# Reordering the prologue of a fused adaLN block: who permutes the scale rows, and where the unpacks and the last modulation product stand

## The chip, the cores and the metric

One core of a Trainium2 chip runs the whole computation in one launch. The metric is device time in microseconds (us), the median over runs of the same kernel.

## The reference, cut to what matters

The block has an attention-like half (a gated scan over time) and a feed-forward half whose weights come as 4-bit words. A vector of conditions gives six modulation rows for each of the four batches.

```python
mod = (silu(c) @ wmod).reshape(4, 6, 1, -1)
sa, ca, ga, sb, cb, gb = (mod[:, i] for i in range(6))
...                                    # ga and gb: sign kept, at least 0.25 in size
h  = layernorm(x) * (1 + ca) + sa      # x: 4 x 2048 x 512
g  = sigmoid(h @ gate_w.T + gate_b)
ug = h * g
d_eff = d + (mean_t(ug) @ d_lr_u @ d_lr_v) / 4
s  = scan over t: s = tanh(a) * s + b * ug
x  = x + ga * (c * s + d_eff * ug)
h  = layernorm(x) * (1 + cb) + sb
gate, up = split(h @ dequant(gate_up).T)   # 2 x 1408 channels
y  = (silu(gate) * up) @ dequant(down).T
x  = x + gb * y / rms(y)
```

A 4-bit weight has a scale for every output and every group of 128 inputs; the scales of gate_up are 4 rows of 2816 half-precision numbers, those of down 11 rows of 512.

## The kernel before, in words

The 8192 tokens are cut into 16 tiles of 512, four to a batch. The scan of a batch needs the mean over all its tokens, so the gated half runs one batch (four tiles, m) ahead of the feed-forward half. The prologue does this for the first four tiles, and also loads and unpacks all weights; then a loop of 16 steps, each of 11 chunks of 128 hidden channels, does the feed-forward half of tile n beside the gated half of tile n + 4. Matrix products are exact to about single precision by splitting operands into a rounded part and a remainder, so that every evacuation of that kind is a copy on ScalarE and a subtraction on VectorE or GpSimd.

Nothing is scheduled by a tool. The list PROLOGUE (from line 248) names work items in order; every engine, and SP's DMA queue, walks the same list and does its own part of each item, waiting on semaphores. The order of the list is thus the order in each queue. An instruction that waits holds up everything behind it on its engine. The items that matter here:

- "stat" and "anorm": row statistics of a tile on VectorE (L882, L887), the small rstd steps on GpSimd (L492 to L500), the normalization on ScalarE (L622). "xT" transposes a tile on TensorE (L1238), "xblk" modulates it on ScalarE (L640) and "split" makes its two parts (L648 on ScalarE, L986 on VectorE).
- "gw": the gate weights are transposed on TensorE (L1356), copied by ScalarE (L747), and VectorE makes their remainder (L1050).
- "unpack" (groups 0 to 3 are gate_up words, 4 to 6 down words): eight shifts on VectorE (L1072) and one mask (L1076). A group's unpack waits until TensorE has transposed all units of the group ahead of it, since all use one buffer.
- "dq": one unit. TensorE transposes four blocks of nibbles (L1378). A gate_up unit (0 to 23) is then copied by ScalarE (L742). A down unit (24 to 34) is multiplied by its scales on VectorE (L1086), copied on ScalarE (L738), and GpSimd makes its remainder (L536). Two banks are used in turn.
- "mod", "modrow", "modT": a modulation product on TensorE (L1339), its evacuation on ScalarE (L725), and its transposition (L1346, L730). The rows CB and SB are written in a scattered order.
- "gate" and "tanh": the gate's products on TensorE (L1251, L1256), tanh on ScalarE (L658), the gating on VectorE (L895); SP then stores the block (L348).
- "scan", "sum", "deff", "tail": the scan of the first tile on VectorE (L929 to L942), the mean (L901), the low-rank product (L1266) and its small vectors, then scan_mul on ScalarE (L665) and the tail on VectorE (L949).
- "yT", "rstdp", "normp", "fix", "hT2": the transposition back (L1274), the addition to x with its statistics (L958, L965, L971), rstd on GpSimd (L508 to L516), the normalization on ScalarE (L630, scattered writing), the fixing of gb on VectorE (L1027 to L1033), and the transposition and modulation that give the first input of the main loop (L1282, L675, L683, L978). The main loop's first product is L1303.

GpSimd permutes the gate_up scale rows as part of the item ("unpack", 0):

```python
pool.wait_ge(S_["gs_in"], 16)
nc.gpsimd.tensor_copy(gsperm[:, :].rearrange("g (o j w) -> g o w j", j=8, w=WPG),
                      gsrow[:, :].rearrange("g (o w j) -> g o w j", j=8, w=WPG)
                      ).then_inc(S_["gs_perm"], 1)
```

TensorE needs the result only at the item "gs" (L1365), after the first two modulation rows.

## Time and profile before

| what | us |
|---|---|
| median of 3 runs (lowest, highest) | 1587.68 (1585.37, 1588.11) |
| profiled execution | 1590.0 |
| its span, first to last instruction | 1588.2 |
| TensorE busy | 1481.6 |
| VectorE busy | 1271.4 |
| ScalarE busy | 852.6 |
| GpSimd busy | 744.9 |
| first product of the main loop starts at | 172.70 |

The profiled execution is one of its own; its time stands beside its span, and the difference lies around the first and last instruction. Lines of the trace give the start of a group of instructions in us from the span's start, its duration, the engine (PE is TensorE, PEld its weight loads, DVE VectorE, ACT ScalarE, POOL GpSimd, SPq the issuing of DMAs on SyncE), the line of the kernel, what is written and read, how many instructions, and in brackets how long the engine was idle just before and what ended that. The chain of waits follows back from the last instruction what each step waited for. The granted clock is given as a share of 2.4 GHz, so 0.50 is 1.2 GHz.

### The profile page before, as it was taken

To read this page: it belongs to the slowest core of one execution; us is meant where nothing else is said; L and a number is where in the kernel's file an instruction comes from. 1 tells how busy PE (TensorE), PEld (TensorE's weight loads), DVE (VectorE), ACT (ScalarE), POOL (GpSimd) and SP (SyncE) were. 2 spreads that over 40 slices of the span, in tenths; PEclk is the share of its full clock that TensorE was granted. 3 is DMA by queue.
4 is the path that set the end of the run, shared out by engine and by line. 5 is a ranking of instruction groups with operands and counts; after the bars stand their busy time and mean duration, and the time that the engine had idled before them with its cause. 6 is when DMAs were issued, how large, how long until landed. Compare 5 with 4: busy or idle time off the path is not lost.

```text
span 1588.2 us, 22103 instructions
## 1 busy us (share of the span) xinstructions
PE 1481.6 (93%) x6738; PEld 1170.0 (74%) x6738; DVE 1271.4 (80%) x2017; ACT 852.6 (54%) x1416; POOL 744.9 (47%) x791
## 2 busy tenths in 40 slices
PE   3886799999999999999999999999999999999997
PEld 2554578888877788888877888888877776777775
DVE  6558777979798897979788897979787887979674
ACT  2662646474655656474655656474655445454542
POOL 3022234546444354546444454546444554545354
PEclk7996899999999999999999999999999999999999
DMA  6353131304022231304122231304122122211110
GB/s 152 129 157 106 60 106 54 126 21 141 33 91 95 67 120 52 134 21 137 37 88 99 67 120 53 134 21 138 35 90 71 60 73 60 74 60 66 41 54 27
DMA packets 79263, 129.87 MB, mean 82 GB/s; under 512 B 15772, under 2 KB 17692, under 8 KB 79144
## 3 DMA queue, kind: packets, MB, share of 16 engines
q1 hardware_dynamic: 79144, 128.45, 24.8%
q8 instruction: 54, 0.88, 0.2%
q14 instruction: 65, 0.53, 0.1%
HBM read 78.08 MB, written 50.34 MB: 81 GB/s over the span
## 4 chain that ended last, share of the span: by engine, by line
PE 74%; DVE 11%; issue 8%; ACT 4%; POOL 2%; DMA 1%; SPq 0%; DVEq 0%; POOLq 0%; ACTq 0%
PE y_ps L1316 8%; PE y_ps L1318 8%; PE y_ps L1317 8%; PE bank L1251 6%; PE gate_ps L1303 6%; PE bank L1303 6%; PE up_ps L1303 6%; PE bank L1304 5%; PE gate_ps L1304 5%; PE up_ps L1304 5%; PE bank L1256 3%; DVE gate_sum L999 2%; DVE up_sum L999 2%; PE bank L1274 2%; PE bank L1282 2%
## 5 line engine op out<-in xcount | busy, mean ns | idle before, releaser
L542 POOL TENSOR_TENSOR up_sum<-up_sum,gate_sum 128x512 f32<-128x512 f32 x176 | 286.8, 1629 | 350.5 <-ACT gate_sum L695 350.5
L549 POOL TENSOR_TENSOR h<-up_sum,h 128x512 fp32r<-128x512 f32 x176 | 229.4, 1303 | 144.8 <-ACT h L701 144.8
L1316 PE MATMUL y_ps<-dn_w,h 128*128 128x512 f32 x704 | 276.9, 393 | 3.2 <-POOL h L549 1.2
L1318 PE MATMUL y_ps<-dn_w,h 128*128 128x512 f32 x704 | 276.4, 393 | 0.0
L1317 PE MATMUL y_ps<-dn_w,h 128*128 128x512 f32 x704 | 276.3, 393 | 0.0
L695 ACT ACTIVATE gate_sum<-gate_sum 128x512 f32<-128x512 f32 x176 | 110.8, 630 | 293.9 <-DVE gate_sum L999 292.8
L1303 PE MATMUL bank<-ffn_x,gu_w 128*128 128x512 f32 x469 | 192.1, 410 | 7.0 <-DVE gate_sum L999 6.4
L1303 PE MATMUL gate_ps<-ffn_x,gu_w 128*128 128x512 f32 x470 | 193.0, 411 | 5.8 <-DVE gate_sum L999 4.8
L1303 PE MATMUL up_ps<-ffn_x,gu_w 128*128 128x512 f32 x469 | 192.2, 410 | 5.7 <-DVE gate_sum L999 5.1
L701 ACT ACTIVATE h<-up_sum 128x512 fp32r<-128x512 f32 x176 | 111.2, 632 | 157.5 <-POOL up_sum L542 157.2
L999 DVE SCALAR_TENSOR_TENSOR gate_sum<-up_ps,gu_scale,gate_sum 128x512 f32<-128x512 f32 x176 | 131.3, 746 | 69.4 <-PE up_ps L1304 69.3
L999 DVE SCALAR_TENSOR_TENSOR gate_sum<-bank,gu_scale,gate_sum 128x512 f32<-128x512 f32 x176 | 131.3, 746 | 68.3 <-PE bank L1304 68.2
L1304 PE MATMUL gate_ps<-ffn_x,gu_w 128*128 128x512 f32 x470 | 184.7, 393 | 0.0
L1304 PE MATMUL bank<-ffn_x,gu_w 128*128 128x512 f32 x469 | 184.2, 393 | 0.0
L1304 PE MATMUL up_ps<-ffn_x,gu_w 128*128 128x512 f32 x469 | 184.1, 392 | 0.0
L999 DVE SCALAR_TENSOR_TENSOR gate_sum<-gate_ps,gu_scale,gate_sum 128x512 f32<-128x512 f32 x176 | 131.3, 746 | 63.4 <-PE gate_ps L1304 63.2
L1316 PEld LDWEIGHTS y_ps<-dn_w,h 128*128 128x128 f32 x704 | 132.8, 189 | 37.9 <-DVE rows L1008 7.1
L1317 PEld LDWEIGHTS y_ps<-dn_w,h 128*128 128x128 f32 x704 | 132.8, 189 | 28.8
L1318 PEld LDWEIGHTS y_ps<-dn_w,h 128*128 128x128 f32 x704 | 133.0, 189 | 28.4
L999 DVE SCALAR_TENSOR_TENSOR up_sum<-bank,gu_scale,up_sum 128x512 f32<-128x512 f32 x176 | 130.4, 741 | 0.1
L999 DVE SCALAR_TENSOR_TENSOR up_sum<-gate_ps,gu_scale,up_sum 128x512 f32<-128x512 f32 x176 | 130.4, 741 | 0.1
L999 DVE SCALAR_TENSOR_TENSOR up_sum<-up_ps,gu_scale,up_sum 128x512 f32<-128x512 f32 x176 | 130.4, 741 | 0.0
(141 smaller groups left out, 2789.2 us busy)
## 6 DMA issues: line engine op xcount, KB each, us to landing
rows<-in_L_attn_u_dram SPq DMA_DIRECT2D x64, 256.0 KB, 4.1
ug_scratch<-ugo SPq DMA_DIRECT2D x64, 256.0 KB, 2.4
chan_p<-ug_scratch SPq DMA_DIRECT2D x64, 256.0 KB, 3.0
xb<-in_L_attn_u_dram SPq DMA_DIRECT2D x64, 256.0 KB, 3.6
xnew_scratch<-xb SPq DMA_DIRECT2D x64, 256.0 KB, 2.0
xb<-xnew_scratch SPq DMA_DIRECT2D x32, 256.0 KB, 4.7
fin<-xnew_scratch SPq DMA_DIRECT2D x32, 256.0 KB, 5.2
out_dram<-xb SPq DMA_DIRECT2D x32, 256.0 KB, 2.0
```

Source lines behind the costliest of these rows:

```text
L542: nc.gpsimd.tensor_tensor(Tu[:, q % 2, :], Tu[:, q % 2, :], Tg[:, q % 2, :], ALU.mult).then_inc(S_["h_ok"], 1)
L549: nc.gpsimd.tensor_tensor(H2[:, q % 2, :], Tu[:, q % 2, :], H1[:, q % 2, :].bitcast(F32), ALU.subtract).then_inc(S_["h2_ok"], 1)
L695: nc.scalar.activation(Tg[:, q % 2, :], Tg[:, q % 2, :], ACT.Silu).then_inc(S_["silu_ok"], 1)
L701: nc.scalar.activation(H1[:, q % 2, :], Tu[:, q % 2, :], ACT.Copy).then_inc(S_["h1_ok"], 1)
L999: nc.vector.scalar_tensor_tensor(out=t, in0=turn[group(q, kind, k) % 3][:, :], scalar=gsc[:, blk, k:k + 1], in1=t, op0=ALU.mult, op1=ALU.a ...
L1251: nc.tensor.matmul(dst[:, :], w[:, k, P * e:P * (e + 1)], h_hi[:, k, :], start=(k == 0 and w is WG1), stop=False)
L1256: ins = nc.tensor.matmul(dst[:, :], WG1[:, k, P * e:P * (e + 1)], h_lo[:, k, :], start=False, stop=(k == DC - 1))
L1303: nc.tensor.matmul(dst[:, :], W[:, k, col:col + P], X1[:, k, :], start=True, stop=False)
L1304: nc.tensor.matmul(dst[:, :], W[:, k, col:col + P], X2[:, k, :], start=False, stop=True).then_inc(S_["grp_mm"], 1)
L1316: nc.tensor.matmul(yps[s][:, :], H1[:, q % 2, rows_], V1[:, i, :], start=(i == 0), stop=False)
L1317: nc.tensor.matmul(yps[s][:, :], H1[:, q % 2, rows_], V2[:, i, :], start=False, stop=False)
L1318: nc.tensor.matmul(yps[s][:, :], H2[:, q % 2, rows_], V1[:, i, :], start=False, stop=(i == NCH - 1)).then_inc(S_["d_mm"], 1)
```

## The change

All of it is in the prologue; the main loop is untouched, and no computation is added or removed.

- The permutation of the scale rows becomes an item of its own, ("perm", 0), done by ScalarE as an ACTIVATE with Copy, behind the transposes of the first tile. SP loads the scale rows and the gate weights ahead of the eight loads of gate_up words.
- The gate weights' items come ahead of the first unpack and the first six units.
- The unpacks of groups 3 to 6 each move ahead: the unpack of group 3 from the start of m = 1 to the end of m = 0, of group 4 from the start of m = 2 to the end of m = 1, of group 5 from the start of m = 3 into m = 2 (ahead of its third gate), of group 6 from behind the scan's tail into m = 3 (ahead of its second gate).
- Units move with them: m = 2 does down units 24 to 29 (before: 24 to 27), m = 3 does 30 to 34 (before: 28 to 31), and none are left behind y (before: 32 to 34).
- The last modulation product, ("mod", 5), goes from behind the transposes of y to right behind the low-rank product; its evacuation goes behind the scan's tail.
- Statistics and normalization of the fifth tile go from within m = 3 to behind the sum, in two halves, and ahead of the transposes of y.

```diff
--- before.py
+++ after.py
@@ -245,25 +245,28 @@
         def gated_block(m, e, fill=()):
             return [("gate", m, e)] + list(fill) + [("tanh", m, e)]
 
-        PROLOGUE = stats(0) + normed(0) + [("xT", 0, c_) for c_ in range(DC)] + unpack(0) + dq_of(0, 0, 6)
-        PROLOGUE += [("gw", k) for k in range(DC)] + unpack(1) + modulation(0) + dq_of(1, 0, 4) + [("modT", 0)]
-        PROLOGUE += modulation(1) + dq_of(1, 4, 6) + unpack(2) + [("modT", 1)]
+        PROLOGUE = stats(0) + normed(0) + [("xT", 0, c_) for c_ in range(DC)] + [("perm", 0)]
+        PROLOGUE += [("gw", k) for k in range(DC)] + unpack(0) + dq_of(0, 0, 6) + unpack(1) + modulation(0)
+        PROLOGUE += dq_of(1, 0, 4) + [("modT", 0)] + modulation(1) + dq_of(1, 4, 6) + unpack(2) + [("modT", 1)]
         PROLOGUE += [x for x in transposed(0) if x[0] != "xT"] + [("gs", 0), ("vec", 0)]
         for m in range(TPB):
             if m:
                 PROLOGUE += transposed(m) + modulation(m + 1)
-                PROLOGUE += unpack(m + 2) + gated_block(m, 0) + [("modT", m + 1)]
+            PROLOGUE += gated_block(m, 0) + ([("modT", m + 1)] if m else [])
+            if m < 2:
+                PROLOGUE += dq_of(m + 2, 0, 2) + gated_block(m, 1) + stats(m + 1) + dq_of(m + 2, 2, 4)
+                PROLOGUE += gated_block(m, 2) + normed(m + 1) + dq_of(m + 2, 4, 6) + unpack(m + 3) + gated_block(m, 3)
+            elif m == 2:
+                PROLOGUE += dq_of(4, 0, 2) + gated_block(m, 1) + stats(m + 1) + dq_of(4, 2, 4) + unpack(5)
+                PROLOGUE += gated_block(m, 2) + normed(m + 1) + dq_of(5, 0, 2) + gated_block(m, 3)
             else:
-                PROLOGUE += gated_block(m, 0) + dq_of(2, 0, 2)
-            PROLOGUE += gated_block(m, 1) + stats(m + 1) + dq_of(m + 2, *((0, 2) if m else (2, 4)))
-            PROLOGUE += [("scan", 0), ("scan", 1)] if m == TPB - 1 else []
-            PROLOGUE += gated_block(m, 2) + normed(m + 1) + dq_of(m + 2, *((2, 4) if m else (4, 6)))
-            PROLOGUE += ([("scan", 2)] if m == TPB - 1 else []) + gated_block(m, 3)
-            PROLOGUE += dq_of(m + 2, 4, 6) if m else []
-        PROLOGUE += [("scan", 3), ("sum", 0), ("deff", 0)] + [("tail", e) for e in range(DC)] + unpack(TPB + 2)
-        PROLOGUE += [("yT", 0), ("yT", 1), ("rstdp", 0), ("yT", 2), ("yT", 3), ("rstdp", 1)] + modulation(5)
-        PROLOGUE += dq_of(TPB + 2, 0, 4) + [("fix", 5), ("normp", 0), ("normp", 1)]
-        PROLOGUE += [("hT2", c_) for c_ in range(DC)]
+                PROLOGUE += dq_of(5, 2, 4) + unpack(6) + gated_block(m, 1) + dq_of(6, 0, 2)
+                PROLOGUE += [("scan", 0), ("scan", 1)] + gated_block(m, 2) + dq_of(6, 2, 3) + [("scan", 2)]
+                PROLOGUE += gated_block(m, 3) + [("scan", 3)]
+        PROLOGUE += [("sum", 0), ("stat", TPB, 0), ("deff", 0), ("mod", 5)] + [("tail", e) for e in range(DC)]
+        PROLOGUE += [("stat", TPB, 1), ("modrow", 5)] + normed(TPB)
+        PROLOGUE += [("yT", 0), ("yT", 1), ("rstdp", 0), ("yT", 2), ("yT", 3), ("rstdp", 1)]
+        PROLOGUE += [("fix", 5), ("normp", 0), ("normp", 1)] + [("hT2", c_) for c_ in range(DC)]
 
         def freed(eng, piece, m, r, bt):
 
@@ -328,11 +331,11 @@
             sp.dma_start(crow, cond).then_inc(S_["cond_in"], 16)
             for s in range(NSUB):
                 load_x_attn(0, s)
+            sp.dma_start(gsrow[:, :], gu_scales).then_inc(S_["gs_in"], 16)
+            sp.dma_start(gwr[:, :, :], gate_w.rearrange("(c p) d -> p c d", p=P)).then_inc(S_["gw_in"], 16)
             gsrc = gu_packed.rearrange("(c w j) k -> j w c k", w=WPG, j=8)
             for j in range(8):
                 sp.dma_start(gpk[WPG * j:WPG * (j + 1), :, :], gsrc[j]).then_inc(S_["gpk_in"], 16)
-            sp.dma_start(gsrow[:, :], gu_scales).then_inc(S_["gs_in"], 16)
-            sp.dma_start(gwr[:, :, :], gate_w.rearrange("(c p) d -> p c d", p=P)).then_inc(S_["gw_in"], 16)
             with nc.allow_non_contiguous_dma(reason="small vectors by channel"):
                 for i, v in enumerate((a, b, c, d, gate_b)):
                     sp.dma_start(vec[:, i, :], v.rearrange("(c p) -> p c", p=P)).then_inc(S_["vec_in"], 16)
@@ -553,11 +556,6 @@
                 kind, q = item[0], item[1]
                 if kind == "stat":
                     rstd_a(q, 2 * item[2], 2 * item[2] + 2)
-                if kind == "unpack" and q == 0:
-                    pool.wait_ge(S_["gs_in"], 16)
-                    nc.gpsimd.tensor_copy(gsperm[:, :].rearrange("g (o j w) -> g o w j", j=8, w=WPG),
-                                          gsrow[:, :].rearrange("g (o w j) -> g o w j", j=8, w=WPG)
-                                          ).then_inc(S_["gs_perm"], 1)
                 if kind == "dq" and q >= NGU:
                     dq_low(q - NGU)
                 if kind == "rstdp":
@@ -768,6 +766,11 @@
                     act.wait_ge(S_["vec_in"], 80)
                     nc.scalar.activation(aa[:, :], vec[:, 0, :], ACT.Tanh).then_inc(S_["vec_tanh"], 1)
                     nc.scalar.activation(gbh[:, :], vec[:, 4, :], ACT.Copy, scale=0.5).then_inc(S_["vec_tanh"], 1)
+                elif kind == "perm":
+                    act.wait_ge(S_["gs_in"], 16)
+                    nc.scalar.activation(gsperm[:, :].rearrange("g (o j w) -> g o w j", j=8, w=WPG),
+                                         gsrow[:, :].rearrange("g (o w j) -> g o w j", j=8, w=WPG),
+                                         ACT.Copy).then_inc(S_["gs_perm"], 1)
                 elif kind == "gs":
                     scales_by_channel()
                 elif kind == "normp":
```

## Rows read from the trace of the kernel before

**Rows 1.** The page: TensorE's busy time, share of the span, instructions.
```profile
PE 1481.6 (93%) x6738; PEld 1170.0 (74%) x6738; DVE 1271.4 (80%) x2017; ACT 852.6 (54%) x1416; POOL 744.9 (47%) x791
```

**Rows 2.** The chain of waits in order of time, 0 to 300 us (start, us, what).
```profile
12.68 13.86 DVE nib L1072 x8
...
37.04 3.61 PE gate_ps L1339 x8
...
164.45 4.34 ACT y_out L630 x4
...
172.70 0.43 PE gate_ps L1303
```

**Rows 3.** Windows of VectorE (us, busy and count, clock, DMA share, GB/s).
```profile
14.50:24.80 10.30, 10.30 (x1) 0.66 0.80 182
...
24.82:26.53 1.71, 1.71 (x7) 0.50 1.05 391
```

**Rows 4.** The timeline, GpSimd's permuting copy (start us, us, engine, line, instruction).
```profile
12.90 11.92 POOL L558 COPY gu_scale_perm<-gu_scale_rows 4x2816 f16<-4x2816 f16 x1 [3.39 <-DMA gu_scale_rows<-_ffn_gate_up_scales_dram]
```

**Rows 5.** Two lines of ScalarE by source (ns: least, median, most).
```profile
L725 ACT ACTIVATE xb<-gate_ps x5: 587/588/1078, 40.7 to 118.7; 4x512 f32<-4x512 f32 x5
...
L742 ACT ACTIVATE gu_w<-y_ps x12: 356/592/602, 29.4 to 90.1; 128x512 fp32r<-128x512 f16 x8, 128x256 fp32r<-128x256 f16 x4
```

**Rows 6.** The timeline of the start, all engines.
```profile
9.54 1.52 ACT L622 ACTIVATE rows<-rows,rsA 128x512 f32<-128x512 f32 x2 [1.02 <-POOL rsA L500]
...
28.25 0.61 PE L1378 MATMUL up_ps<-ident,nib 128*128 128x128 f16 x4 [14.10 <-DVE nib L1076]
...
32.62 0.60 ACT L747 ACTIVATE gate_hi<-gate_ps 128x512 fp32r<-128x512 f32 x1 [0.26 <-PE gate_ps L1356]
...
36.31 0.68 DVE L1050 TENSOR_TENSOR gate_w<-bank,gate_hi 128x512 fp32r<-128x512 f32 x1
...
36.91 2.10 DVE L1072 TENSOR_SCALAR nib<-gu_words 128x352 int32<-128x352 int32 x8
...
39.04 1.63 DVE L1076 TENSOR_SCALAR nib<-nib 128x2816 int32<-128x2816 int32 x1
```

**Rows 7.** Windows of TensorE, at the start; its granted clock stands behind the count.
```profile
12.00:14.00 2.00, 2.00 (x11) 1.00 1.03 356
...
34.00:36.00 2.00, 1.51 (x8) 0.79 0.00 0
```

**Rows 8.** The timeline, TensorE's last modulation product.
```profile
155.12 4.86 PE L1339 MATMUL gate_ps<-wm,cT 128*4 128x512 f32 x8
```

**Rows 9.** The timeline of VectorE and TensorE, m = 0 and m = 1.
```profile
69.11 0.69 DVE L895 SCALAR_TENSOR_TENSOR ugo<-xb,chan_p 128x512 f32<-128x512 f32 x1 [4.22 <-ACT xb L658]
...
88.73 0.40 PE L1378 MATMUL up_ps<-ident,nib 128*128 128x128 f16 x4 [1.94 <-ACT gu_w L742]
...
89.77 0.69 DVE L895 SCALAR_TENSOR_TENSOR ugo<-xb,chan_a 128x512 f32<-128x512 f32 x1 [4.59 <-ACT xb L658]
```

**Rows 10.** The timeline of VectorE, m = 2.
```profile
109.38 0.88 DVE L895 SCALAR_TENSOR_TENSOR ugo<-xb,chan_p 128x512 f32<-128x512 f32 x1 [1.28 <-ACT xb L658]
```

**Rows 11.** GpSimd's remainders and VectorE's scans by source line (ns: least, median, most).
```profile
L536 POOL TENSOR_TENSOR dn_w<-raw,dn_w x11: 1263/1287/2197, 108.4 to 164.6; 128x512 fp32r<-128x512 f32 x11
...
L932 DVE TENSOR_TENSOR_SCAN y_out<-vecs,y_out,chan_p x4: 1283/1786/2386, 130.5 to 141.4; 128x511 f32<-128x511 f32 x4
```

**Rows 12.** The timeline of VectorE, m = 3.
```profile
125.67 0.69 DVE L895 SCALAR_TENSOR_TENSOR ugo<-xb,chan_a 128x512 f32<-128x512 f32 x1 [2.58 <-ACT xb L658]
...
129.11 0.69 DVE L1086 TENSOR_TENSOR raw<-up_ps,dn_scales 128x512 f32<-128x512 f16 x1
```

**Rows 13.** The timeline of the prologue's end.
```profile
143.13 1.84 PE L1266 MATMUL bank<-lru,umean 128*128 128x4 f32 x8 [7.92 <-DVE umean L901]
...
151.80 0.68 DVE L958 TENSOR_TENSOR xb<-bank,xb 128x512 f32<-128x512 f32 x1
...
159.38 0.20 POOL L516 TENSOR_TENSOR rsP<-rsP 128x2 f32<-128x2 f32 x1
```

## Prediction

> **What bounds the kernel now.** I read the page's busy times first, then the chain of waits in order of time, then the timeline of the stage that the change touches, engine by engine. TensorE is busy for 93% of the span [rows 1], and the time it is not lies mostly ahead of the main loop. In the chain [rows 2] the main loop's first projection starts at 172.70; everything ahead of it is the prologue, and the whole change lies there. The loop behind it keeps its order, so I count the change as what that 172.70 becomes and let it reach the end unshortened.
>
> Three things set the 172.70. The first is the first unpack: its eight shifts take 13.86 us [rows 2], but the same eight take 2.10 later [rows 6]. The windows of VectorE [rows 3] show why: one single shift fills 14.50 to 24.80, and the other seven that are counted from 24.82 take 1.71 together. What ran beside it and ended at 24.82 is GpSimd's permuting copy, 12.90 + 11.92 [rows 4]. The second is the long last phase of gating (m = 3), where VectorE carries scans, statistics and down words. The third is the end, where ScalarE's four normalizations start only at 164.45 [rows 2], behind the last modulation product [rows 8] and the last three down units.
>
> **The change, part by part.** All times are of the one profiled execution: 1590.0 us, 1.8 more than its span and 2.3 above the median of 1587.68. I work out differences there and take them off the median.
>
> *Start.* The permutation goes to ScalarE, behind its second pair of normalizations (9.54 + 1.52 = 11.06 [rows 6]). No row shows a 4x2816 operation there. Of the five 4x512 rows of modulation, the plain ones take 0.59 and the slowest, with the same scattered writing, 1.08 [rows 5]; a plain evacuation of 256 elements takes 0.36 and one of 512 0.59, 0.9 ns an element. So 2816 elements cost 2.7 us if plain; 5.4 at the scattered pace, 1.9 ns; and 11.9 if ScalarE is no faster than GpSimd [rows 4]. I take 5.4, as its writing is that of the scattered row: done at 16.5.
> The Trainium skill (ScalarE: Activation LUTs, What ACT_TABLE_LOAD costs) gives 186 ns plus 0.833 ns an element for an ACTIVATE of whatever function, from which I estimate 2.5 us; the plain evacuations agree (0.9), the scattered row does not (1.9). By it the sum would be 1.3 us better, since TensorE's transposes then come last.
> The gate weights now go ahead of the first words. From ScalarE's first copy of them to VectorE's last remainder takes 4.4 us (32.62 to 36.99 [rows 6]); with both first transposes waiting ready and all at the low clock I take 4.6: 21.1. Their load is 1 MB; at 356 GB/s [rows 7] the words that it overtakes land 2.9 later, 15.6 instead of 12.68. VectorE's gate work up to 21.1 covers that; without cover it costs 2.9. The scale rows, 22 KB, land before 11. The small vectors and the two modulation loads keep their places in SP's queue behind all of this.
> Then the first unpack without GpSimd beside it: 2.10 + 1.63 + 0.03 [rows 6], to 24.9. The six units of words, and with them TensorE, take 3.3 until the next work issues (28.25 to 31.5, the first of these in [rows 6]): the first modulation product starts at 28.2 instead of 37.04 [rows 2]. There the clock matters. The granted clock lay at 1.2 GHz up to within the slice 34 to 36 [rows 7], so the old product ran in 3.61 at 2.4 GHz. The new one comes with TensorE idle between gate weights and words. I give it the 4.86 of the last product, part at either level [rows 8]; ends 3.6 and, all low, 7.2. It ends at 33.1 instead of 40.65. The second unpack, 28.4 to 32.2, is beside it. **Start: -7.6**, ends -5.2 (all low) and -9.8 (fast, plain permutation).
>
> *m = 0.* The fourth unpack, 3.73, comes ahead of the last gated block, in VectorE's idle 4.22 there [rows 9]. GpSimd's small rstd steps fall beside it, and an instruction of VectorE can hold one: 0 to 1.6 (the longest of them). As most are shorter, **+0.5.** Without the idle it would cost 3.7.
>
> *m = 1.* That unpack leaves the start of this phase, and the next one goes into the idle 4.59 [rows 9]. The last two units of words no longer stand behind the fourth gate, where TensorE waited 1.94 for ScalarE [rows 9]; transposes of the next rows can follow the normalization. **-1.5**, ends 0 and -1.9.
>
> *m = 2.* Two down units more, and the down words' next unpack (2.7, by size from [rows 6]) directly ahead of the third gated block, which had 1.28 idle before it [rows 10]. So that block is 1.4 later, and behind it come its two units, ScalarE's copies of them and the fourth tanh. The next modulation product stands between this and the next gate and covers a part: **+1.1**, ends 0 and +3.6.
> The end +3.6 is the standstill of the start again: GpSimd's two remainders (1.26 each at the least [rows 11]) now lie beside that unpack, and at the start a shift stood for a whole GpSimd instruction [rows 3, 4]. That would add 2.5. The scans, which have remainders beside some of them, spread from 1.28 to 2.39 [rows 11], 1.1 at the most.
> The Trainium skill (SBUF — State Buffer, Who interferes with whom) says that the first of a two-port VectorE operation and a GpSimd one to issue holds the shared port pair for its whole instruction. By it both moved unpacks get the 2.5, and the sum would be the one of the first rival below; the scans' rows bear it out only in part.
>
> *m = 3.* The unpack that was hidden here leaves. In VectorE's 2.58 idle ahead of the second gated block [rows 12] now stand two units (0.7 each) and the last unpack (2.0 by size): 0.8 over. Behind it the statistics of the next tile leave (from that block's end, 126.36, to 129.11, 2.8 [rows 12]), and of four units three stay, -0.7. Bare sum -2.7; with remainders beside the unpack 2.5 worse. **-2.0**, ends -3.4 (one remainder less beside the third scan) and -0.2.
>
> *End.* The first half of the moved statistics (1.4) lies in VectorE's wait for the low-rank product, 1.84 [rows 13]; the second half in its wait for the first transposed y; the four normalizations (3.0, twice the pair of [rows 6]) in ScalarE's wait for the first y rows. If those covers go, 1.4 to 3.0 comes back. The last product now stands between the low-rank one (ends 144.97 [rows 13]) and the first y: at 4.86 to 7.2 it ends at 149.8 to 152.2, I take 5.8: 150.8, plus 1.1 of transposes 151.9. The first addition stood at 151.80 [rows 13] behind the unpack that has left: no change. The four rounds end in GpSimd's last rstd step at 159.58 [rows 13], also unchanged. But the normalizations no longer wait until 164.45 for product, units and copies; two are done by then, two follow (1.08 each, from 4.34 for four [rows 2]) to 161.8, where it was 168.8. The four fixing steps of gb come ahead of the first remainder of x, as before. **-6.9**, ends -5.5 and -7.9.
>
> *Queues.* SP: the scale loads for down units stand earlier, each ahead of a store of gated rows, but each waits for a unit that VectorE does before that store's block: 0, and up to a unit's 0.7 if one is late. GpSimd: two remainders now stand ahead of the rstd chain of the fourth tile; their units come a whole gate before its statistics, so 0; 2.5 if they came together.
>
> **Sum:** -7.6 + 0.5 - 1.5 + 1.1 - 2.0 - 6.9 = -16.4, so 1571.3. All best ends together are -23.0, all worst -5.7.
>
> **Rivals.** *The unpacks are held.* Both moved down unpacks are held by two remainders each: m = 2 is +3.6 and m = 3 -0.2, sum -12.1, 1575.6. For it stands the start [rows 3, 4]; against it the scans [rows 11], and that GpSimd may be done first. *The permutation is as slow as on GpSimd*, 11.9: the start gains 1.1, sum -9.9, 1577.8. The scattered row [rows 5] speaks against it. *It was not the copy.* If the loads that ran beside it had held the shift, the first unpack stays slow and the start gains perhaps 1.5: 1577.4. Against it: 391 GB/s still flowed while seven shifts took 1.71 [rows 3]. *Slower:* the permutation sits ahead of gate weights, words and every product, so each microsecond over 5.4 is lost; from 21.8 us (7.7 ns an element) the change loses. At 30 us it gives +8.2, 1595.9. No row comes near; GpSimd's copy is 4.2 ns an element. *Better:* high clock, plain permutation and no holding: about -20.7, 1567.
>
> **How the numbers follow.** Forecast 0.62; unpacks held 0.16; slow permutation 0.06; not the copy 0.03; better 0.08; slower 0.02; and 0.03 that the main loop's first step waits for something that does not move along and the gain shrinks to within 0.2%, which is 3.2 us and about what a measurement of this kernel can tell from nothing. The range goes from the better case with 1 us to spare, 1566, to the slow cases' 1578. Only the slower case and the shrunken one lie on the other side: faster 0.95, same 0.03, slower 0.02.
>
> **What would show it.** Right: no shift over 0.5 us in the first unpack, the permutation on ScalarE at 5 to 6 us, first product near 28, first projection near 156. Third gated block of m = 2 later behind its unpack, the last product directly behind the low-rank one, normalizations of the first tile ending about 2.2 us behind GpSimd's rstd. Wrong: a permutation of 10 us or more, a long shift that remains, gates at 1.2 GHz in m = 2 and 3, or a first projection at 156 with a total that does not follow.

## The result, and the profile after

Over 18 runs of each kernel the median is 1583.72 us after (1581.91 to 1588.85) and 1590.20 before; the ratio is 0.9966, 95% interval 0.9958 to 0.9974: 5.4 us less (4.1 to 6.7); the two medians themselves are 6.5 apart. The forecast was 1571.3, range 1566 to 1578, against a before of 1587.68 (three runs). The direction came out, the size did not: about a third of the gain came. The profiled execution after spans 1581.3 us, 6.9 less than that of before.

The page after: TensorE's work is what it was [rows 1], 4.6 us less busy.

```profile
PE 1477.0 (93%) x6738; PEld 1165.8 (74%) x6738; DVE 1258.8 (80%) x2017; ACT 865.0 (55%) x1417; POOL 736.0 (47%) x790
```

To see where the time went I cut the prologue at six events: the start of the first gate product of m = 0, 1, 2 and 3, the mean of u, and the main loop's first product (its start in the timeline, 172.35 in before; the chain of the prediction puts it at 172.70). The windows view of before, a line for each of the five stretches between them (us, length, then busy time and count of PE, PEld, DVE, ACT and POOL, granted clock, DMA share, GB/s):

```profile
51.04:73.92 22.88, 20.48 (x95) 12.94 (x95) 10.99 (x28) 16.21 (x30) 2.84 (x8) 0.93 0.34 119
73.92:96.33 22.41, 20.38 (x99) 13.93 (x98) 12.94 (x36) 13.81 (x24) 2.93 (x8) 0.92 0.44 150
96.33:118.61 22.28, 18.97 (x93) 12.26 (x92) 13.04 (x32) 13.52 (x22) 8.33 (x12) 1.00 0.52 149
118.61:142.82 24.21, 14.72 (x69) 11.06 (x68) 21.14 (x43) 8.95 (x14) 9.22 (x12) 0.81 0.40 132
142.82:172.35 29.53, 16.35 (x61) 9.14 (x61) 18.12 (x41) 12.17 (x19) 6.23 (x11) 0.62 0.21 72
```

The same windows after:

```profile
49.75:73.09 23.34, 20.56 (x94) 12.98 (x95) 14.65 (x37) 16.21 (x30) 3.12 (x8) 0.93 0.35 110
73.09:94.25 21.16, 19.23 (x99) 12.55 (x99) 11.37 (x33) 13.82 (x24) 3.27 (x8) 1.00 0.47 159
94.25:122.97 28.72, 20.46 (x101) 13.94 (x100) 17.63 (x36) 15.03 (x24) 10.16 (x14) 0.88 0.42 128
122.97:146.15 23.18, 14.57 (x73) 11.18 (x72) 19.54 (x36) 6.87 (x11) 7.71 (x5) 0.86 0.37 126
146.15:169.26 23.11, 14.85 (x48) 7.30 (x49) 15.24 (x37) 13.45 (x20) 5.56 (x16) 0.65 0.28 92
```

The difference of the two views, beside the terms of the forecast (the loop's row ends with the first of the last step's four additions to the output):

| stretch | forecast | measured |
|---|---|---|
| start, up to the first gate product | -7.6 | -1.29 |
| m = 0 | +0.5 | +0.46 |
| m = 1 | -1.5 | -1.25 |
| m = 2 | +1.1 | **+6.44** |
| m = 3 | -2.0 | -1.03 |
| end, mean of u to the loop's first product | -6.9 | -6.42 |
| prologue | -16.4 | -3.09 |
| loop, to its last step's additions | 0 | -3.81 |

Two terms, the start and m = 2, carry 11.65 of the 13.3 us that are missing. The table sets one execution beside one; how much its rows vary between executions is told under "The loop" and in the part on the prediction. The timeline after, in the start:

```profile
10.71 12.05 ACT L771 ACTIVATE gu_scale_perm<-gu_scale_rows 4x2816 f16<-4x2816 f16 x1
...
22.30 0.88 ACT L745 ACTIVATE gate_hi<-gate_ps 128x512 fp32r<-128x512 f32 x1
...
27.20 2.10 DVE L1075 TENSOR_SCALAR nib<-gu_words 128x352 int32<-128x352 int32 x8
...
34.42 5.02 PE L1342 MATMUL gate_ps<-wm,cT 128*4 128x512 f32 x8
```

ScalarE's permutation takes 12.05 us, as long as GpSimd's [rows 4], and the first copy of the gate weights stands behind it, though their transposes had started at 13.57. The unpack is freed (2.10, no long shift), but starts only behind the gate weights.

The timeline after, in m = 2:

```profile
107.13 3.84 DVE L1075 TENSOR_SCALAR nib<-dn_words 128x256 int32<-128x256 int32 x8
...
107.62 2.59 POOL L539 TENSOR_TENSOR dn_w<-raw,dn_w 128x512 fp32r<-128x512 f32 x2
...
112.37 0.58 PE L1381 MATMUL up_ps<-ident,nib 128*128 128x128 f16 x4 [8.12 <-DVE nib L1079]
...
113.14 0.77 PE L1254 MATMUL bank<-h_hi,gate_hi 128*128 128x512 f32 x1
```

TensorE had done the third gate at 104.25 and stood still for 8.12 us: the next thing in its order is a unit of the words of group 5, and behind that group's first two units stands the fourth gate, which needs no words at all. It begins at 113.14, at 1.2 GHz (granted clock 0.50 from 109.0 to 115.8). Beside the eight shifts, 3.84 instead of the 1.7 that group 4's eight took, lie GpSimd's two remainders. In m = 3 the pattern is repeated, ahead of the third gate:

```profile
128.58 3.59 DVE L1075 TENSOR_SCALAR nib<-dn_words 128x192 int32<-128x192 int32 x8
...
128.81 2.56 POOL L539 TENSOR_TENSOR dn_w<-raw,dn_w 128x512 fp32r<-128x512 f32 x2 [11.77 <-ACT dn_w L736]
...
133.31 0.59 PE L1381 MATMUL up_ps<-ident,nib 128*128 128x128 f16 x4 [3.60 <-DVE nib L1079]
```

The timeline after, at the end; [rows 2, 8, 13] have the lines of before:

```profile
148.23 6.14 PE L1342 MATMUL gate_ps<-wm,cT 128*4 128x512 f32 x8
...
155.00 0.69 DVE L961 TENSOR_TENSOR xb<-bank,xb 128x512 f32<-128x512 f32 x1 [0.71 <-PE bank L1277]
...
159.73 2.29 ACT L628 ACTIVATE y_out<-xb,rsP 128x512 f32<-128x512 f32 x2 [1.91 <-POOL rsP L519]
...
163.43 2.26 ACT L628 ACTIVATE y_out<-xb,rsP 128x512 f32<-128x512 f32 x2 [1.41 <-POOL rsP L519]
```

Here the forecast's picture holds: the product directly behind the low-rank one, mostly at 1.2 GHz, and two normalizations done before the last rstd; they wait for GpSimd and no longer for units.

### The profile page after: what moved, and what is told of

The parts are those of the page before. It is cut to its first block, busy times and chain, and to the rows that moved or that the text cites. A ratio compares the mean times of both kernels' runs of the same rounds, so it can differ in the third digit from the quotient of the medians.

```text
span 1581.3 us, 22103 instructions
## 1 busy us (share of the span) xinstructions
PE 1477.0 (93%) x6738; PEld 1165.8 (74%) x6738; DVE 1258.8 (80%) x2017; ACT 865.0 (55%) x1417; POOL 736.0 (47%) x790
## 4 chain that ended last, share of the span: by engine, by line
PE 74%; DVE 11%; issue 8%; ACT 4%; POOL 2%; DMA 0%; DVEq 0%; POOLq 0%; SPq 0%; ACTq 0%
PE y_ps L1319 8%; PE y_ps L1321 8%; PE y_ps L1320 8%; PE bank L1254 6%; PE bank L1306 6%; PE gate_ps L1306 6%; PE up_ps L1306 6%; PE bank L1307 5%; PE up_ps L1307 5%; PE gate_ps L1307 5%; PE bank L1259 3%; DVE gate_sum L1002 2%; DVE up_sum L1002 2%; PE bank L1277 2%; PE bank L1285 2%
## 5 line engine op out<-in xcount | busy, mean ns | idle before, releaser
L699 ACT ACTIVATE h<-up_sum 128x512 fp32r<-128x512 f32 x176 | 111.2, 632 | 158.5 <-POOL up_sum L545 158.2
```

The source lines that it names most:

```text
L699: nc.scalar.activation(H1[:, q % 2, :], Tu[:, q % 2, :], ACT.Copy).then_inc(S_["h1_ok"], 1)
```

## The experiments

**The permutation on GpSimd again, the rest as after.**

```diff
-                elif kind == "perm":
-                    act.wait_ge(S_["gs_in"], 16)
-                    nc.scalar.activation(gsperm[:, :].rearrange("g (o j w) -> g o w j", j=8, w=WPG),
...
+                if kind == "perm":
+                    pool.wait_ge(S_["gs_in"], 16)
+                    nc.gpsimd.tensor_copy(gsperm[:, :].rearrange("g (o j w) -> g o w j", j=8, w=WPG),
...
```

> The permutation goes back to GpSimd, in the place that the changed kernel gives it; loads, gate weights first and all the rest as in the changed kernel. Theory: GpSimd copies from 9.3 to 21.2; the gate weights' remainders read one operand from SBUF and one from PSUM and are not held, so they end at about 19.3; one shift of the first unpack is held up to 21.2, the unpack ends at 25, the first modulation product starts at about 28.3 instead of 34.4, and the main loop at 163.2. Rival: GpSimd holds VectorE's remainders too; then they end at about 24, the product starts near 31.5 and the loop near 166.4.

The timeline of that kernel:

```profile
9.15 12.18 POOL L561 COPY gu_scale_perm<-gu_scale_rows 4x2816 f16<-4x2816 f16 x1
...
18.69 4.60 DVE L1075 TENSOR_SCALAR nib<-gu_words 128x352 int32<-128x352 int32 x8
```

1577.24 us, first product at 163.74 instead of 169.26, 5.5 sooner. A shift is held again until the copy ends, at 21.33, but now it starts at 18.69 behind the gate weights, and the hold costs 2.5 and not 11.8. The theory's 163.2 came nearly out, and the rival does not hold: the remainders of the gate weights, beside the same copy, took no more than 0.69 each.

**The permutation on VectorE.** Same edit with VectorE's tensor_copy.

> The permutation of the scale rows is done by VectorE, idle there from 7.7 to 23.2 us, instead of by ScalarE; all else as in the changed kernel. Theory: ScalarE's 12.05 us stand on the path ahead of the gate weights. If VectorE takes 3 us for it (its elementwise pace), the gate weights are done at about 19.3, the first modulation product starts at about 26.5 instead of 34.4 and the main loop at about 161.5. Rival: the scattered two-byte writing costs 12 us on every engine; then VectorE ends at 19.7, its remainders end at about 22.5, and the main loop starts at about 164.5.

GpSimd's and VectorE's timelines:

```profile
8.37 6.06 DVE L1093 COPY gu_scale_perm<-gu_scale_rows 4x2816 f16<-4x2816 f16 x1
...
8.54 5.94 POOL L495 TENSOR_TENSOR rsA<-mvA,consts 128x2 f32<-128x2 f32 x1 [1.56 <-DVE mvA L885]
```

The copy halves, but now VectorE holds GpSimd: a step of 0.20 us takes 5.94, and ScalarE's second pair of normalizations starts at 15.65 instead of 9.29. The first gate product comes at 48.26, 1.5 sooner than after; m = 0 (24.71), m = 2 (29.83) and the loop (1406.0) took longer in this execution, the loop's first product stood at 169.22, and the time is 1586.14 us. Neither the theory (3 us, 161.5) nor the rival (12 us, 164.5) came out.

**What such copies cost.** The kernel after with single copies of 4 partitions appended at its end (added work, 1649.76 us in all): written with a stride and read in order (as the permutation does), read with a stride and written in order, and plain.

```diff
+            trial = [(dst16[:, 0:n16], src16[:, 0:n16]), (jw(dst16, n16), wj(src16, n16)),
...
+            for i, (o_, i_) in enumerate(trial):
+                nc.scalar.activation(o_, i_, ACT.Copy).then_inc(S_["ident_ok"], 1)
```

> Copies of four partitions added at the end, each alone: on ScalarE 2816 two-byte elements plain, with scattered writing, with gathered reading; 1408 four-byte elements in the same three ways; 1408 from two to four bytes and from four to two with scattered writing; then the three two-byte ones on VectorE and on GpSimd. Theory: writing two bytes at a stride is what costs 4.2 ns an element. Then the scattered two-byte copy takes 12, the plain one 2.6, the gathered one under 6, four-byte scattered writing 2.6 to 2.9 (1.9 ns), two to four bytes the same, four to two bytes 6. Rival: the pattern of three free dimensions costs, whatever the size of an element; then gathered and scattered copies all cost 4.2 ns an element: 12 for 2816 and 6 for 1408.

Timelines of ScalarE (plain, strided write, strided read; the last row is a strided write of four-byte elements) and of GpSimd (strided write, strided read):

```profile
1582.88 2.55 ACT L925 ACTIVATE y_out<-chan_a 4x2816 f16<-4x2816 f16 x1
1585.46 11.95 ACT L925 ACTIVATE y_out<-chan_a 4x2816 f16<-4x2816 f16 x1
1597.44 5.14 ACT L925 ACTIVATE y_out<-chan_a 4x2816 f16<-4x2816 f16 x1
...
1604.02 2.56 ACT L925 ACTIVATE y_out<-chan_a 4x1408 f32<-4x1408 f32 x1
```
```profile
1630.42 11.91 POOL L627 COPY y_out<-chan_a 4x2816 f16<-4x2816 f16 x1
1642.38 5.11 POOL L627 COPY y_out<-chan_a 4x2816 f16<-4x2816 f16 x1
```

Per element: 4.2 ns for two-byte elements written with a stride on either engine, 1.8 if they are read with one, 0.9 plain; 1.8 for four-byte elements written with a stride. On VectorE the first three are 2.2, 0.93 and 0.31 (6.11, 2.63 and 0.88 us). Two copies of 1408 elements on ScalarE, both written with a stride, show that the size that is written counts: 6.10 us from four bytes to two, 2.55 from two to four. So the theory holds, and the pattern of three dimensions alone is not the price. The strides of the two sides differ, though: 32 bytes writing and 16 reading for two-byte elements, 64 and 32 for four-byte ones; no run has the same stride on both sides.

**Read with a stride instead.** The permutation on GpSimd as in e3_perm_pool, both views in the order o, j, w; the cut is against that run.

```diff
-                    nc.gpsimd.tensor_copy(gsperm[:, :].rearrange("g (o j w) -> g o w j", j=8, w=WPG),
-                                          gsrow[:, :].rearrange("g (o w j) -> g o w j", j=8, w=WPG)
+                    nc.gpsimd.tensor_copy(gsperm[:, :].rearrange("g (o j w) -> g o j w", j=8, w=WPG),
+                                          gsrow[:, :].rearrange("g (o w j) -> g o j w", j=8, w=WPG)
```

> The kernel after with the permutation moved back to GpSimd (as in the earlier run e3_perm_pool) and written the other way round: both views run o, j, w, so that the elements are read with a stride and written one behind the other. Theory (the price of the copy is that of two-byte elements written with a stride, 4.2 ns each; read with a stride they cost 1.8): the copy takes 5.1 us instead of 12.18, from 9.15 to about 14.3; the remainders of the statistics and the first unpack follow at once, the first unpack's two operations end near 22.4 instead of 24.96, the first modulation product starts near 26 instead of 28.4, and the first product of the main loop near 161.2 instead of 163.74. Rival (the length comes from the number of elements, not from the direction): copy near 12, everything as in e3_perm_pool. A second rival: the copy is short, but the words' transfer or TensorE's column of transposes then ends last, and the first modulation product stays near 28.

The timeline of that kernel:

```profile
9.07 5.23 POOL L561 COPY gu_scale_perm<-gu_scale_rows 4x2816 f16<-4x2816 f16 x1
...
18.82 2.10 DVE L1075 TENSOR_SCALAR nib<-gu_words 128x352 int32<-128x352 int32 x8
...
26.05 5.09 PE L1342 MATMUL gate_ps<-wm,cT 128*4 128x512 f32 x8
```

The copy, the unpack and the products come where the theory had them: first product 161.02, 8.24 sooner than after, 1574.64 us. The five stretches behind the start are within 0.03 us of those of after, so that all of it lies in the start; e3_perm_pool differs by the direction alone, and from it 2.7 are gained. Beside it the same edit to the kernel before, alone:

> The kernel before with one edit: GpSimd's copy reads with a stride and writes one behind the other. Theory: the copy takes 5.1 us instead of 11.92 and ends near 18.0 instead of 24.8; the first unpack, which was held until it ended, ends near 21.4 instead of 28.2; the first modulation product starts near 30 to 31 instead of 37.0, the first gate near 45 instead of 51.0, and the first product of the main loop near 165.5 instead of 172.35, as nothing between is changed. Rival (the start is set by the words' transfer): the first modulation product moves by less than 2 us.

The copy took 5.15 us from 13.79, and the eight shifts 6.87 instead of 13.86, ending 2.0 behind the copy's end: it was the copy that had held them. The first modulation product came at 31.31, 5.7 sooner; the first gate at 46.91, 4.1 sooner, as that product now ran mostly at 1.2 GHz (5.3 us instead of 3.6); the loop's first product at 168.96, 3.4 sooner and not 6.8, as m = 0 took 24.58 us instead of 22.88 with the granted clock at 0.50 from 65.5. Even so that one edit moves the loop's start about as far as the whole change does (3.4 and 3.1, one execution of each); 1581.20 us.

**The order of the transfers.** f1_pool_gather with the gate weights' load behind the words again.

```diff
-            sp.dma_start(gwr[:, :, :], gate_w.rearrange("(c p) d -> p c d", p=P)).then_inc(S_["gw_in"], 16)
             gsrc = gu_packed.rearrange("(c w j) k -> j w c k", w=WPG, j=8)
             for j in range(8):
                 sp.dma_start(gpk[WPG * j:WPG * (j + 1), :, :], gsrc[j]).then_inc(S_["gpk_in"], 16)
+            sp.dma_start(gwr[:, :, :], gate_w.rearrange("(c p) d -> p c d", p=P)).then_inc(S_["gw_in"], 16)
```

> The kernel of f1_pool_gather with the order of SP's transfers undone: the gate weights issued behind the eight transfers of FP4 words, as before; the list of work unchanged, gate rows first. Theory (the order of the transfers must go with the order of work): the gate weights land some 2.5 to 5 us later, the first transposes of the gate rows start at 15 to 18 instead of 13.57, the first unpack behind them at 20 to 23 instead of 18.82, the first modulation product near 28 to 30 instead of 26.05, the first product of the main loop near 163 to 165 instead of 161.02. Rival (the engines and not the transfers set the pace there): all of these within 0.7 us of f1_pool_gather.

The timeline of that kernel; the first row waits for the gate weights' load:

```profile
15.93 1.11 PE L1359 MATMUL gate_ps<-ident,chan_p 128*128 128x128 f32 x4 [0.47 <-DMA chan_p<-in_L_attn_gate_w_dram]
...
21.04 2.10 DVE L1075 TENSOR_SCALAR nib<-gu_words 128x352 int32<-128x352 int32 x8
```

First transposes of the gate rows 2.4 later, the unpack 2.2, the first gate 2.1 (43.50), the first product 1.9 (162.94), 1576.46 us: the theory's mechanism, a little under its sizes. The order of the transfers is worth 2.1 of the start. With it the first tile's own last rows come later too: they landed at 8.34 instead of 6.66, and over all traces at 7.0 to 8.8 where the words follow them directly (five) and at 6.7 to 7.5 where the scale rows and gate weights do (thirteen). In this run the gate weights came last all the same.

**The two units behind the fourth gate.**

```diff
-                PROLOGUE += gated_block(m, 2) + normed(m + 1) + dq_of(5, 0, 2) + gated_block(m, 3)
+                PROLOGUE += gated_block(m, 2) + normed(m + 1) + gated_block(m, 3) + dq_of(5, 0, 2)
```

> Down units 28 and 29 go behind the fourth gate of m = 2; their unpack stays where the change put it. Theory: in the changed kernel TensorE stands 8.1 us in front of unit 28, which needs that unpack, and the fourth gate stands behind it. Then the gate runs right behind the third (from about 104.3), and the first product of the main loop moves from 169.3 to about 165. Rival: VectorE sets the phase with unpack and third block in any order; then the first product stays within 1 us of 169.3.

The timeline, the fourth gate of m = 2:

```profile
103.99 0.39 PE L1254 MATMUL bank<-h_hi,gate_hi 128*128 128x512 f32 x1
```

And its window of m = 2:

```profile
94.15:120.05 25.90, 20.40 (x102) 14.16 (x101) 17.46 (x36) 14.91 (x24) 10.14 (x14) 0.87 0.54 161
```

The fourth gate starts 9.2 us sooner and the stretch is 25.90 instead of 28.72: 2.8 of the 6.4 us were the order of TensorE's queue. First product 166.04, 1582.43 us. 3.6 us remain over before, and they lie behind the fourth gate, which now starts 9.8 behind the stretch's start (12.0 in before). The unpack still takes 3.84 there, and TensorE now waits for it at the same two units, ahead of the transposes of the next rows:

```profile
112.27 0.59 PE L1381 MATMUL up_ps<-ident,nib 128*128 128x128 f16 x4 [5.40 <-DVE nib L1079]
```

ScalarE had normalized those rows by then (108.25 to 111.17), so that part of the wait may still be the order; no run moves the units further. The loop took 1405.5 here instead of 1402.9, so that the time shows little of the gain.

**The unpack ahead of the units before it**, so that no remainder lies beside it; the two units of m = 2 stay late.

```diff
-                PROLOGUE += dq_of(4, 0, 2) + gated_block(m, 1) + stats(m + 1) + dq_of(4, 2, 4) + unpack(5)
+                PROLOGUE += dq_of(4, 0, 2) + gated_block(m, 1) + stats(m + 1) + unpack(5) + dq_of(4, 2, 4)
...
-                PROLOGUE += dq_of(5, 2, 4) + unpack(6) + gated_block(m, 1) + dq_of(6, 0, 2)
+                PROLOGUE += unpack(6) + dq_of(5, 2, 4) + gated_block(m, 1) + dq_of(6, 0, 2)
```

> The kernel after with the two last transpose units of m=2 behind the fourth gate (as in e1_units_late), and in both m=2 and m=3 the unpack listed ahead of the units that precede it. Theory (the shift of unpack 5 took 3.84 us instead of 1.71 because GpSimd's two remainders lay beside it, and held it): the shift is done ahead of the remainders and takes 1.7 to 1.9 us again, unpack 6 likewise; the gate waits in m=3 (3.6 us on the mask) shrink to under 1 us, umean starts near 141.5 instead of 143.24 and the first product of the main loop near 164.5 instead of 166.04. Rival (the length of the shift has to do with the words themselves, not with GpSimd): shifts stay at 3.6 to 3.9 us, and the first product stays within 0.5 us of 166.04, or is later, as the units that are moved back are missed by TensorE.

The shifts of the down words by source line (count, then ns: least, median, most):

```profile
L1075 DVE TENSOR_SCALAR nib<-dn_words x24: 250/283/291, 88.4 to 134.0; 128x256 int32<-128x256 int32 x16, 128x192 int32<-128x192 int32 x8
```

The window of m = 2 of the same kernel:

```profile
97.96:128.41 30.45, 24.07 (x102) 14.37 (x101) 16.18 (x37) 14.91 (x24) 11.76 (x14) 0.78 0.53 165
```

The longest shift is 0.29 us (1.36 in after), and the eight of group 5 take 1.68: what lay beside them had held them. The expected gain did not come: m = 2 became 30.45 us, 4.55 more than in e1_units_late, of which 3.67 are TensorE's busy time (24.07 for 20.40) at a mean clock of 0.78 instead of 0.87. The trace shows where the 4.55 come from:

```profile
113.19 1.23 ACT L736 ACTIVATE dn_w<-raw 128x512 fp32r<-128x512 f32 x2 [7.77 <-DVE raw L1089]
...
122.75 5.73 PE L1342 MATMUL gate_ps<-wm,cT 128*4 128x512 f32 x8
```

ScalarE's copies of the units that were put behind the unpack stand ahead of the next rows' normalization, which starts 16.9 behind the stretch's start instead of 14.1. The modulation product behind those rows starts 2.4 later than in e1_units_late and, mostly at 1.2 GHz, takes 5.73 instead of 3.60, 2.1 more. First product 173.85, 1587.08 us; of the 7.8 over e1_units_late 3.2 are m = 0 (26.55), which the edit does not touch. So the hold is shown; its price on the chain, at most the 2.2 us of the shifts, is not, as this edit has a cost of its own in ScalarE's queue.

**The last modulation product still earlier**, directly behind the fourth gate's products, in TensorE's idle time.

```diff
-                PROLOGUE += gated_block(m, 3) + [("scan", 3)]
+                PROLOGUE += gated_block(m, 3, [("mod", 5)]) + [("modrow", 5), ("scan", 3)]
...
```

> The kernel after with the last modulation product directly behind the fourth gate's products of m=3 instead of behind the low-rank product, and its row addition behind that gate's tanh. Theory (TensorE stands idle from 141.2 to 146.46 there, waiting for VectorE's scans, so that the product costs nothing, and 6.1 us of it are taken from between the low-rank product and the first transposes of y, of which some 1.5 lie on the path, as the rest has the residual additions beside it): the first product of the main loop starts near 167.8 instead of 169.26. Rival (the end is set by the last norm chain on VectorE and ScalarE: residual additions, rstd, norm_p): the first product stays within 0.5 us of 169.26. The other side: the low-rank product is put off by the product ahead of it, and the first product comes over 0.5 us later.

The timeline of that kernel:

```profile
141.46 3.60 PE L1342 MATMUL gate_ps<-wm,cT 128*4 128x512 f32 x8
...
168.03 0.78 PE L1306 MATMUL gate_ps<-ffn_x,gu_w 128*128 128x512 f32 x1
```

At 2.4 GHz now (3.60), and the end is 21.55 us (146.48 to 168.03) instead of 23.11; the theory's 167.8 nearly came, and the loop took 1.4 longer; 1583.19 us. **And undone**, behind y as before:

> The kernel after with one part undone: the last modulation product and its row addition stand again behind the transposes and statistics of y. Theory (the move is what lets the norm products of the end start sooner, as ScalarE's row addition stands ahead of them and waits for the product): the first residual addition starts near 153.8 instead of 155.0, the modulation product near 157 and ends near 161 to 163, the norm products on ScalarE start behind it at 161.5 to 164 instead of 159.73, and the first product of the main loop comes near 171 to 173 instead of 169.26. Rival (the end's gain comes from the down words' last units alone, which are no longer there): the first product near 168 to 169.3, no later than in after.

The timeline with it undone:

```profile
161.95 5.12 PE L1342 MATMUL gate_ps<-wm,cT 128*4 128x512 f32 x8
...
167.60 4.31 ACT L628 ACTIVATE y_out<-xb,rsP 128x512 f32<-128x512 f32 x4
...
175.49 0.78 PE L1306 MATMUL gate_ps<-ffn_x,gu_w 128*128 128x512 f32 x1
```

The mean of u came at 150.60 there, as m = 0 took 26.6 us with its modulation product at 1.2 GHz; from it to the first product are 24.89 us, 1.8 more than after. The normalizations wait for the product's row as the theory said; the four then run without a break (4.31), and 1.8 is the low end of the 1.7 to 3.7 expected. The other 4.6 of the end's 6.4 remain with the product moved back: it is what the unpack and the units that left make, by elimination, as no run puts them back alone. 1591.14 us in all.

**Three together:** gathered permutation on GpSimd, units late, product early.

> Three edits to the kernel after at once: the permutation on GpSimd, read with a stride and written in order (f1_pool_gather: first product of the main loop 161.02 instead of 169.26); the two last transpose units of m=2 behind the fourth gate (e1_units_late: a further 3.2); the last modulation product behind the fourth gate's products of m=3 (f4_mod_early: a further 1.2). Theory (the three sit on different stretches of one chain and add): the first product near 156.6, 12.7 us sooner than after and 15.8 sooner than before; the loop behind it takes 1401 to 1406 us as in every run so far, the time 1569 to 1573 us, ratio to before near 0.988. Rival (what one stretch gains the next gives back, as buffers and TensorE's clock set in): the first product at 158.5 or later, the ratio 0.991 or above.

1573.43 us, ratio 0.9893 (0.9878 to 0.9907): it beats both kernels. f1_pool_gather alone stood at 1574.64 in its one execution, so what the other two edits add to the time is not shown. The first product came at 160.47 in its trace, not 156.6, and over 158.5 it was the rival's sign; the ratio is the theory's and excludes the rival's 0.991. The windows view says why, for m = 0 and the end:

```profile
42.82:67.88 25.06, 22.74 (x95) 13.92 (x95) 15.38 (x38) 16.22 (x30) 3.12 (x8) 0.82 0.36 120
...
138.95:160.47 21.52, 9.76 (x40) 6.92 (x41) 15.04 (x37) 12.98 (x19) 5.60 (x16) 0.53 0.30 99
```

The gains of m = 2 (26.96) and the end (21.52) are there; m = 0, which no edit touches, took 25.06 instead of 23.37 (clock 0.82 instead of 0.93), and the start 1.4 more. With the first two units of m = 3 put behind its third gate as well,

```diff
-                PROLOGUE += dq_of(5, 2, 4) + unpack(6) + gated_block(m, 1) + dq_of(6, 0, 2)
-                PROLOGUE += [("scan", 0), ("scan", 1)] + gated_block(m, 2) + dq_of(6, 2, 3) + [("scan", 2)]
+                PROLOGUE += dq_of(5, 2, 4) + unpack(6) + gated_block(m, 1)
+                PROLOGUE += [("scan", 0), ("scan", 1)] + gated_block(m, 2) + dq_of(6, 0, 3) + [("scan", 2)]
```

> The kernel g1_all with the same remedy in m=3: the first two transpose units of the last group of down words behind the third gate, as they need the unpack that VectorE does in that stretch. In after TensorE waited 3.60 us there. Theory (VectorE and not TensorE sets the pace of m=3: the mean of u starts when its scans are through): the third gate starts some 3 us sooner against its forerunner, but the mean of u and the first product of the main loop move by less than 1 us against g1_all. Rival (as in m=2, the wait is on the chain): the first product 2.5 to 3.5 us sooner than in g1_all.

the third gate starts 6.56 us behind the first (10.74 in g1_all), and m = 3 is 23.34 us instead of 22.95: there VectorE sets the pace, and TensorE's wait cost nothing. This trace had m = 0 at 23.17, and the first product at 156.52, which is the sum expected of g1_all; its loop took 1409.6, 1577.05 us in all.

**The loop.** Two more traces of each kernel, unchanged.

> The kernel before, unchanged, for a second trace of its loop. Theory (the stretches of low clock in the loop vary from one execution to the next): the loop takes between 1401 and 1408 us, about 1.3 us more for each stretch at a granted clock of 0.5, and it is not the same number as in the first trace in all of the four runs. Rival (they belong to the kernel): 1406 to 1407.5 us with four such stretches again, and after 1402 to 1403.5 us with two.

> The kernel after, unchanged, for a second trace of its loop. Theory: the loop takes between 1401 and 1408 us by its number of stretches of low clock, and the prologue up to the first product 168 to 174 us, by the clock in its first row block. Rival: 1402 to 1403.5 us with two such stretches, as in the first trace.

> The kernel before, unchanged, for a third trace. Theory: as for h1_before, and the two differ from each other or from the first trace by 1.3 us or more in the loop. Rival: the same 1406 to 1407.5 us.

> The kernel after, unchanged, for a third trace. Theory: as for h2_after; the means of the loop over the three traces of each kernel lie within 2 us of each other. Rival: they lie 3 us or more apart, before above after.

| trace | first product | loop | granted clock 0.50 in the loop, from (without the one in its first step, which all six have) |
|---|---|---|---|
| before | 172.35 | 1406.69 | 485.4, 843.8, 1314.8, 1482.1 |
| h1_before | 175.64 | 1401.37 | 488.8 |
| h3_before | 173.11 | 1406.77 | 486.2, 1199.6, 1315.6, 1482.9 |
| after | 169.26 | 1402.88 | 1307.1, 1392.4 |
| h2_after | 171.78 | 1402.87 | 1309.6, 1395.0 |
| h4_after | 168.66 | 1402.87 | 1306.5, 1391.8 |

A window of before ahead of such a stretch, and the stretch itself:

```profile
840.00:843.80 3.80, 1.74 (x8) 1.20 (x9) 3.34 (x4) 2.42 (x4) 1.62 (x2) 1.00 0.74 246
843.80:847.20 3.40, 3.40 (x11) 2.73 (x10) 2.58 (x4) 0.00 (x0) 1.00 (x1) 0.50 0.57 195
```

TensorE is busy for 1.74 of 3.80 us, at a boundary between batches, and then works 3.4 us at 1.2 GHz. Stalls of the same sizes stand at the same places of the loop in all traces, before and after (at each of these boundaries one of 1.64 to 1.67 us, in the last steps some of 1.05 to 1.24); the low clock follows some of them in some executions. The loop of before took 1401.37 once, less than any of after, and f2_before_gather, with the loop and list of before, 1401.32 with no such stretch. So the 3.8 us of the first pair are no step of the change. But three traces of after agree at 1402.87, as their rival had it, and the means differ by 2.07 us (1404.94 and 1402.87), just outside the theory's 2 and short of the rival's 3. With the experiments the difference goes: the loop's code is the same in all 18 traces, and it took 1404.0 us in the mean of the four with the list of before (1401.3 to 1406.8) and 1403.9 in the fourteen others (1402.3 to 1409.6). Whether the list of after itself makes the low clock rarer stays open. The prologue's mean gain over the three traces of each is 3.8 us (173.70 and 169.90), a little short of the measured 4.1 to 6.7; with the loop's 2.07 it would be 5.9.

## Why the prediction was wrong

*The start: the price of one instruction.* The step that failed is "2816 elements cost 2.7 us if plain; 5.4 at the scattered pace, 1.9 ns; and 11.9 if ScalarE is no faster than GpSimd. I take 5.4, as its writing is that of the scattered row". It measured 12.05. The chain was right, the term mis-sized by 6.65, and -7.6 + 6.65 = -0.95 stands beside the measured -1.29 (-2.6 in the mean of three traces of each, as the first gate of before came between 51.0 and 53.5); this was the rival with 0.06. The row chosen [rows 5] writes four-byte elements with a stride, and the permutation writes two-byte ones: 1.8 and 4.2 ns in e4_prices. The pace of GpSimd's copy of the same elements [rows 4], which I took for GpSimd's slowness, was the copy's own (e4_prices, on both engines). By the Trainium skill (ScalarE: Activation LUTs, What ACT_TABLE_LOAD costs) 186 ns and 0.833 ns an element make an estimated 2.5 us; the plain copy took 2.55, the strided one 11.95, so the measurement decides.

*m = 2: an order read on one engine.* The step is "So that block is 1.4 later, and behind it come its two units, ScalarE's copies of them and the fourth tanh", priced +1.1 with +3.6 as the worst. It followed VectorE's queue. On TensorE's the two units belong to the group that is just being unpacked, and the fourth gate stands behind them: 8.12 us idle. Moving them back took 2.8 of the 6.44 away (e1_units_late). The hold by GpSimd's remainders, which I had as the worst end at 2.5, came: 3.84 for the eight shifts, 1.68 without remainders beside them (f3_unpack_first). The remaining 3.6 lie behind the fourth gate, where TensorE stands 5.40 before the same two units; what the hold, the order and the low clock each add there was not told apart. The Trainium skill's rule (SBUF — State Buffer, Who interferes with whom), by which the first to issue of a two-port VectorE operation and a GpSimd one holds the shared ports for its whole instruction, agrees with the trace in both directions: shifts held by remainders and by the copy (4.60), and GpSimd's 0.20 us step held for 5.94 by VectorE's copy.

*The end* came out by its mechanism, within 0.5 us (-6.42; -6.46 in the mean of three traces of each kernel). *m = 0* (+0.46) and *m = 1* (-1.25) came as near in the one pair, but m = 1 by luck, through the clock, which its reasons do not name: with the list of before it took 22.4 us in the two traces that have a stretch at 1.2 GHz in it and 21.4 in the two that have none (h1_before, f2_before_gather), and after, with the experiments, 21.2 in all traces but one. Without that stretch the change is worth 0.2 there and not 1.5; whether it makes the stretch rarer (two of four, one of fourteen) stays open. What made up m = 0 was not tested. *m = 3* gained 1.0 of 2.0: the hold of its unpack came here too (3.59), and g4_late2 shows that TensorE's wait behind it is no part of it.

*The loop.* "I count the change as what that 172.70 becomes and let it reach the end unshortened" held as far as the means of all traces show (1404.0 and 1403.9); its time varies by more than 5 us between executions all the same, which no term had.

*The range.* It took the rivals one at a time. The slow permutation and the held unpacks both came, and added up they make -16.4 + 6.5 + 4.3 = -5.6, so 1582.1, beyond the 1578. That this lies beside the measured -5.4 is partly luck, as m = 2 lost more than the hold, by the queue that was not read.

## What to carry to other kernels

Price a strided copy from a row with the same element size and the same side strided; where there is none, the slowest row of another engine may be the price of the access and not of that engine, as it was here between GpSimd and ScalarE (VectorE took half). When work moves in a list that all engines walk, read each queue for itself: whose data does the moved item need, and what stands behind it that needs none of it? Put such an item behind the independent work. And when two rivals do not exclude each other, let the range hold both at once.

## What the hardware showed that was not expected

Two-byte elements written with a stride of 32 bytes cost 4.2 ns each on ScalarE and on GpSimd alike, 11.95 and 11.91 us for 2816, and 5.14 and 5.11 if they are read with a stride, of 16 bytes, and written in order; for four-byte elements on ScalarE the side makes little difference (2.56 written with 64 bytes, 2.72 read with 32, for 1408). And the granted clock falls or not at the same stall from one execution to the next: m = 0, which the experiments leave alone, took 23.2 to 23.5 us in nine of the traces of after and its variants and 24.7 to 26.6 in the five others, at a mean granted clock of 0.93 in the nine and 0.81 to 0.86 in the five.
